# An early-fusion transformer kernel: q, k, v made two images ahead, V transposed four heads at a time, and steps of GpSimd and VectorE put in another order

**Profile.** One profiled execution on the slowest core, in us unless ns is written; L12 is line 12 of the kernel. 1 busy time (PEld: TensorE's weight loads), 2 busy tenths in 40 slices (PEclk: granted clock), 3 DMA queues, 4 the chain that ended last, 5 costly groups with the idle time before them and its releaser, 6 DMA issues. The chain is left out here.

```text
span 6269.0 us, 138221 instructions
## 1 busy us (share of the span) xinstructions
PE 5335.8 (85%) x51650; PEld 3920.4 (63%) x51650; DVE 2795.9 (45%) x5115; ACT 2287.1 (36%) x4908; POOL 1829.5 (29%) x3568
## 2 busy tenths in 40 slices
PE   4788888888888888888888888888868989989666
PEld 3565665656665665656665665666547888878655
DVE  2334333433444333443344333343437666656455
ACT  1333333334333333333333333333333333333233
POOL 1233333333333333333333333333332112111000
PEclk9777777777777777777777777777775555555666
DMA  3333343334333343334333343333232322231121
GB/s 57 48 47 47 49 57 53 46 47 50 60 49 46 48 53 58 46 47 49 60 50 46 47 52 61 46 47 50 46 77 62 73 57 64 60 74 34 59 68 61
DMA packets 727166, 336.36 MB, mean 54 GB/s; under 512 B 580572, under 2 KB 665652, under 8 KB 725452
## 3 DMA queue, kind: packets, MB, share of 16 engines
q1 hardware_dynamic: 726860, 331.79, 32.4%
HBM read 197.34 MB, written 134.25 MB: 53 GB/s over the span
## 5 line engine op out<-in xcount | busy, mean ns | idle before, releaser
L1098 DVE TENSOR_REDUCE nmx<-P 91x3 f32<-91x816 f32 x512 | 512.9, 1002 | 791.3 <-PE P L534 789.8
L575 PE MATMUL P<-hs,w_s 128*128 128x272 f32 x2048 | 819.7, 540 | 0.0
L1126 DVE TENSOR_TENSOR hs<-gl,P 128x544 f32<-128x544 f32 x512 | 369.2, 721 | 871.3 <-PE P L649 574.2
L568 PE MATMUL P<-x,w_s 128*128 128x272 f32 x2048 | 738.0, 493 | 15.3 <-ACT gl L909 15.3
L902 ACT ACTIVATE qs<-P 3x272 bf16<-3x272 f32 x512 | 197.2, 385 | 1140.3 <-PE P L594 1137.2
L909 ACT ACTIVATE gl<-P,vec_s 128x272 f32<-128x272 f32 x1024 | 435.9, 484 | 440.8 <-PE P L568 435.6
L568 PEld LDWEIGHTS P<-x,w_s 128*128 128x128 f32 x2048 | 457.9, 238 | 220.1 <-issue 72.2
L575 PEld LDWEIGHTS P<-hs,w_s 128*128 128x128 f32 x2048 | 479.8, 258 | 106.8 <-issue 27.3
L679 POOL TENSOR_TENSOR nparts<-nmx,ones_s 91x3 bf16<-91x3 f32 x512 | 107.9, 211 | 1412.7 <-DVE nmx L1098 1343.5
L927 ACT ACTIVATE pT<-P 91x816 f32<-91x816 f32 x512 | 433.7, 847 | 152.9 <-PE P L549 137.9
L725 POOL TENSOR_TENSOR rstd<-sd,mhalf_s 91x3 f32<-91x3 f32 (+1 forms) x194 | 194.4, 1002 | 876.6 <-ACT sd L831 876.5
(11 more groups left out here) (200 smaller groups left out, 9219.2 us busy)
## 6 DMA issues: line engine op xcount, KB each, us to landing
kin<-feat_d SPq DMA_DIRECT2D x68, 768.0 KB, 8.9
feat_d<-feat SPq DMA_DIRECT2D x128, 318.5 KB
xb<-in_x SPq DMA_DIRECT2D x64, 429.0 KB, 3.3
qk_d<-parts SPq DMA_DIRECT2D x512, 51.0 KB, 6.9
qs<-qk_d SPq DMA_DIRECT2D x384, 68.0 KB, 2.3
ks<-qk_d SPq DMA_DIRECT2D x384, 68.0 KB, 2.3
feat_d<-feat SPq DMA_DIRECT2D x64, 315.0 KB
rd<-read_d SPq DMA_DIRECT2D x192, 45.5 KB
```

Of the source, the lines that this page charges most:

```text
L568: last = mm(P[:, 2 * (e % 2) + k, 0:L], w1_s[:, e, k * D:(k + 1) * D], x2[:, p, :], start=True, stop=True)
L575: last = mm(P[:, 7, 0:L], w2_s[:, e, k, :], hs[:, e, k, :], start=False, stop=(e == E1 - 1 and k == 1))
L1098: V.tensor_reduce(nmx[:, h % 2, :], P[0:RT, 0:2, 0:3 * HALF].rearrange("p a (t c) -> p t a c", t=3), AX.XY, ALU.max, negate=True).then_inc ...
L1126: V.tensor_tensor(hs[:, e, :, :], gl[:, e % 2, :, :], P[:, 4 + e % 2, 0:L].unsqueeze(1).to_broadcast([128, 2, L]), ALU.mult)\
```

**Timings so far.**

| | before |
|---|---|
| median of three runs | 6270.61 us (6268.81 to 6287.2) |
| profiled execution | 6270.81 us, span 6269.0 us |
| TensorE matmul busy | 5335.8 us, 85% |
| VectorE, ScalarE, GpSimd busy | 45%, 36%, 29% |
| DMA queue of the loads and stores | 32.4% of 16 engines' span |
| mean granted TensorE clock | 0.71 of full speed |

**Computes.**

```python
h = tokens(x, W, b, cls_token, pos_emb)
h = concatenate([h, txt], axis=1)                       # 64 x 272 x 128
# attention on u = layernorm(h), 8 heads of 16
Q, K, V = u @ Wq.T + bq, u @ Wk.T + bk, u @ Wv.T + bv
Q, K, V = (m.reshape(B * H, L, dh) for m in (Q, K, V))  # rows of H*dh, regrouped
attn = softmax(einsum('bqd,bkd->bqk', Q, K) * dh ** -0.5)
context = einsum('bqk,bkd->bqd', attn, V).reshape(B, L, D)
out = context @ Wo.T + bo + u
h = h + (layernorm(out) * gamma + beta)
# experts on xf = layernorm(h)
probs = softmax(xf @ Wr.T + br)
comb = probs where it is one of the two largest of its token, else 0
hid = gelu(einsum('nd,edh->enh', xf, W1) + b1)
o = einsum('enh,ehd->end', hid, W2) + b2
h = h + einsum('ne,end->nd', comb, o)
# then linear attention over the images, and a second expert layer
```

**Change tried.** Q, k and v are made two images ahead rather than one, so the schedule begins two rounds earlier in place of a preamble; `qk_d`, `v_d` and `kept` become double. The patch tokens' addition of the position (`embed`) is the first step of VectorE's round. V is stored whole and loaded with four heads under each other, so that 2 x 3 transposes of 113 rows (`turned`) stand where 24 of 17 rows stood; the second three come after head 1. The biases and the first expert's `down` move ahead of the first `maxima`. The head loads are 6 transfers rather than 12, the first of the round but for x, and the contexts come back before the stores of q and k. On GpSimd the split of q and k runs after heads 5, 6, 7 and the loop rather than at heads 4 to 7; the products and the gates' split move by one head; `keep` gets a second addition. VectorE ranks the gates at steps 3 and 5 rather than 6 and 7. Steps of the expert loop (`second`) move one place later.

```diff
         def schedule(round_):
 
-            for i in range(5):
+            for i in range(-2, 5):
                 round_(i, i % 2)
...
-            def store_v(b):
+            def store_v(b, f):
 
                 sp.wait_ge(v_out, b + 1)
-                for j in range(H):
-                    sp.dma_start(v_d[:, :, j * T:(j + 1) * T],
-                                 qkvT[j * DH:(j + 1) * DH, 2, :].rearrange("d (h t) -> d h t", h=H)).then_inc(v_stored, 16)
-                    if j == 0 and known(b, 2):
-                        sp.wait_ge(den_in, (b - 1) * 16)
-                    if j == 1 and known(b, 2):
...
             def load_heads(b, f):
 
-                sp.wait_ge(v_stored, (b + 1) * 16 * H)
-                sp.dma_start(vd[1:DH + 1, :, :], v_d).then_inc(v_in, 16)
                 sp.wait_ge(qk_stored, (b + 1) * 16 * H)
-                for a, dst in ((0, qs), (1, ks)):
-                    for n, pair in enumerate(PAIRED):
-                        sp.dma_start(dst[n * DH:(n + 1) * DH, f, :, :], qk_d[:, a, pair[a], :, :]).then_inc(qk_in, 16)
-                    if a == 0 and known(b, 2):
-                        sp.wait_ge(wo_mm, b - 1)
+                for row, part, n in GROUPS:
+                    rows = slice(row, row + n * DH)
+                    sp.dma_start(qs[rows, f, :, :], qk_d[f, :, 0, part, :, :].unsqueeze(1).to_broadcast([DH, n, H, L]))\
+                      .then_inc(qk_in, 16)
+                    if row == 0:
+                        sp.wait_ge(v_stored, (b + 1) * 16)
+                    sp.dma_start(ks[rows, f, :, :], qk_d[f, :, 1, 0:n, :, :]).then_inc(qk_in, 16)
+
+            def load_v(b, f):
+
+                if known(b, 1):
+                    sp.wait_ge(v_tr, b * 2)
+                src = v_d[f].rearrange("(j d) (c g t) -> g d c j t", j=H, c=2, g=4)
+                for g in range(4):
+                    sp.dma_start(vd[32 * g + 1:32 * g + DH + 1, :, :].rearrange("d c (j t) -> d c j t", j=H), src[g])\
+                      .then_inc(v_in, 16)
...
                     if there(i + 1):
-                        sp.wait_ge(text_ready, i + 1)
-                        load_text(ahead)
-                    if there(i + 1):
-                        store_v(i + 1)
+                        load_heads(i + 1, 1 - p)
+                        load_v(i + 1, 1 - p)
+                    if there(i + 3):
+                        sp.wait_ge(text_ready, i + 3)
+                        load_text(beyond)
+                    if there(i + 2):
+                        store_v(i + 2, p)
                     if there(i):
                         sp.wait_ge(ctx_out, i * 2 + 1)
-                        if there(i - 1) and not there(i + 1):
-                            sp.wait_ge(den_in, i * 16)
-                            sp.wait_ge(cfm_in, i * 16)
                         store_contexts(0)
-                    if there(i + 1):
-                        store_qk(i + 1)
-                    if there(i):
                         sp.wait_ge(ctx_out, i * 2 + 2)
                         store_contexts(1)
-                    if there(i + 1):
-                        load_heads(i + 1, 1 - p)
-                    if there(i):
-                        if there(i - 1) and not there(i + 1):
-                            sp.wait_ge(wo_mm, i)
                         sp.wait_ge(sum_stored, (i + 1) * 16 * 2)
                         sp.dma_start(den[:, :], sum_d.to_broadcast([H, DH, L])).then_inc(den_in, 16)
                         sp.wait_ge(ctx_stored, (i + 1) * 16 * H)
                         sp.dma_start(cfm[:, :], ctx_d).then_inc(cfm_in, 16)
+                    if there(i + 2):
+                        store_qk(i + 2, p)
...
@@ -481,9 +475,9 @@
                         last = mm(P[0:GATES, 6, s:s + RT], comb_parts[:, t, :, :].rearrange("p c e -> p (c e)"),
                                   ident_h[0:RT, 0:RT], start=True, stop=True)
                     last.then_inc(comb_tr, 1)
-                elif k == 12 and ends:
+                elif k == 13 and ends:
                     pe.wait_ge(ln_y.diag_ready, i)
-                    if known(i, 2):
+                    if there(i - 2):
                         pe.wait_ge(combT_ready, i - 1)
...
+                elif k == 4 and which:
                     pe.wait_ge(ln_b.squared, i)
                     for half in which:
                         last = variance(half)
                     last.then_inc(ln_b.var_mm, 1)
...
+            def turned(b, c):
+
+                if c:
+                    pe.wait_ge(vaug_ready, b * 2 + 1)
+                else:
+                    pe.wait_ge(v_in, (b + 1) * 16 * 4)
+                    if known(b, 1):
+                        pe.wait_ge(ctx_out, b * 2)
+                for t, (k0, nk) in enumerate(KT):
+                    last = nc.tensor.transpose(P[0:nk, 4, 128 * t:128 * t + CTX_ROWS], vd[:, c, k0:k0 + nk],
+                                               ident_s[0:CTX_ROWS, 0:CTX_ROWS])
+                last.then_inc(v_tr, 1)
...
                 def __call__(self, i, p):
                     heads, experts, downs = there(i), there(i - 2), there(i - 3)
                     if heads:
-                        pe.wait_ge(v_in, (i + 1) * 16)
                         if known(i, 3):
                             pe.wait_ge(hs_ready, (i - 2) * E1)
                         pe.wait_ge(max_ready, i * H + 1)
                         scores(i, 1, p)
-
-                        for h in range(H):
-                            for t, (k0, nk) in enumerate(KT):
-                                c = (h * 3 + t) * (DH + 1)
-                                last = nc.tensor.transpose(P[0:nk, 5, c:c + DH + 1], vd[:, h, k0:k0 + nk],
-                                                           ident_s[0:DH + 1, 0:DH + 1])
-                        last.then_inc(v_tr, 1)
-                        pe.wait_ge(vaug_ready, i + 1)
+                        turned(i, 0)
+                    if downs:
+                        biases(i, p)
+                        down(i - 3, 0)
+                    if heads:
                         maxima(i, 0)
...
@@ -626,11 +631,11 @@
                             maxima(i, h + 1)
                         if heads:
                             shifted(i, h, p)
-                        if downs:
-                            if h == 0:
-                                biases(i, p)
-                            down(i - 3, h)
+                        if downs and h + 1 < E1:
+                            down(i - 3, h + 1)
                         first(2 * h + 1, i, p)
+                        if heads and h == 1:
+                            turned(i, 1)
...
-                    if there(i + 2):
-                        tokens(i + 2)
+                    if there(i + 3):
+                        tokens(i + 3)
...
+                if known(b, 2):
+                    pool.wait_ge(h1_ready, b - 1)
+                pool.wait_ge(ln_t.ready, b + 1)
+                tt(xkept[:, p, :], xn1[:, p, :], vec("bo").to_broadcast([128, L]), ALU.add).then_inc(kept_ready, 1)
+                tt(kept[:, p, :], h0[:, p, :], vec("beta").to_broadcast([128, L]), ALU.add).then_inc(kept_ready, 1)
...
@@ -794,29 +794,28 @@
                             maximum_parts(i, h)
                         if h == 0 and there(i - 3):
                             base(i, p)
-                        if h == 1 and there(i + 1):
-                            inverse_deviation(ln_t, i + 2, slice(1, 2))
+                        if h == 1 and there(i + 2):
+                            inverse_deviation(ln_t, i + 3, slice(1, 2))
                         if there(i - 4):
-                            products(h, i - 4, p)
-                        if h == 4 and there(i - 2):
+                            products(h + 1, i - 4, p)
+                        if h == 5 and there(i - 2):
                             split_gates(i - 2)
-                        if h >= 4 and there(i + 1):
-                            split_qk(h - 4, i + 1)
-                        if h == 5 and there(i - 1):
+                        if h == 7 and there(i - 1):
                             inverse_deviation(ln_y, i, slice(0, 1))
+                        if h >= 5 and there(i + 2):
+                            split_qk(h - 5, i + 2)
+                    if there(i + 2):
+                        split_qk(3, i + 2)
                     if there(i - 4):
                         features(i - 4, p)
+                    if there(i + 1):
+                        keep(i + 1, 1 - p)
                     which = halves(i - 1, i - 3)
                     if which:
                         inverse_deviation(ln_b, i, slice(which[0], which[-1] + 1))
-                    if there(i):
-                        keep(i, p)
 
...
@@ -928,10 +929,10 @@
                               P[0:RT, 2:4, 0:3 * HALF].rearrange("p a (t c) -> p a t c", t=3),
```

(163 more changed lines are left out.)

80 lines of the change are left out of this document (36 added, 44 removed).

**Estimate beforehand.** The prediction took TensorE, at a granted clock averaging 0.75, to bound the image stage. Waits 250 us plus clock 335 us minus 10 us for filling gave 575 us less: 5,695 us, between 5,400 and 5,990 us.

**Outcome.** Faster: a run takes 15.8% less time than it did.

The changed kernel takes 5283.57 us (median, 5281.88 to 5291.13) against 6273.38 us for the kernel before on the same chip: a ratio of 0.8421, 95% interval 0.8406 to 0.8437. That is 990 us less, where 575 us were forecast. Nearly all of it lies in the image stage: its last matmuls end at about 4,612 us in the trace before (not at about 4,710, as was said ahead of the forecast) and at 3,626 us after, and the stage behind it begins at 4642.1 and at 3656.1 us, 986 us earlier.

The account below looks back on a forecast made before the run.

Parts of the forecast that it names:

- the clock's term: Image stage: TensorE's average granted clock rises from 0.75 to 0.82, shortening its matmuls; 335 us less.
- the forecast's own formula: Image stage: a higher average clock shortens 708 us busy in 800 to 648; 60 us, over some 4,450 us 335 us.
- short waits alone do not pull the clock down: Stretch with no heads left: clock 0.98 with TensorE busy 62.01 of 70 us; no size of its own.
- The waits' own term: Image stage: waits for patch sum, copy of transposed V and GpSimd at head 4, 369 us, of which 250 us go.
- two filling rounds: Schedule's start: two rounds that fill the pipeline in place of the preamble cost perhaps 10 us.
- The strongest way to the other side: Image stage: chains end too late, q and k splits stall last heads, clock stays 0.75; about 6,310 us; slower 0.05.

**Why the gain was forecast too small.**

**The direction was right and the size was not.** Forecast were 5,695 us with 5,400 as the lower bound; measured were 5283.57 us. The kernel's image stage is bound by TensorE, whose matmuls take 1.13 us in groups of four at a granted clock of 1.00 (2.4 GHz) and 2.12 us at 0.50 (1.2 GHz). The main cause of the gain is that the clock stays up: averaged over the stage it goes from 0.76 to 0.91. TensorE's busy time there falls by 818 us, from 3,996 to 3,177, and its idle time by 168 us, from 616 to 449. Fewer matmuls explain little of the 818: the 24 transposes of V took 1.82 us an image at the upper level and the new six take two times 0.47 us, some 56 us over 64 images. Two groups of 2,048 matmuls with the same work became 310 us shorter.

**The step that failed is the size of the clock's term.** The forecast took one average of the granted clock, 0.75, and let it rise to 0.82, worth 335 us; no row gave the 0.82. Measured in the same stretch of the stage were 0.92, for which the forecast's own formula gives 728 us, and of the busy time some 760 us went apart from the transposes. The trace of the kernel before allowed a closer count. In nearly every round of some 70 us the clock went to 0.50 three times: near the round's start (62 falls of 13.9 us on average), behind a wait of 3.1 us at head 5, counted from 0 (62 of 10.7 us), and in the expert loop (59 of 11.6 us); 2,253 us in all. In the changed kernel only the fall at the start is left (63 of 9.7 us, in a round of some 55 us), with 660 us in all. The same matmuls take about twice as long at the lower level, so the second and third fall together are worth some 680 us, an estimate from their 1,352 us. Nor were these the falls that the forecast had in mind: it took away the waits in front of the first and the second and named none in front of the third, and the second and third went. Its premise that short waits alone do not pull the clock down, read from the stretch without heads, does not carry over to the rest of the stage: in the expert loop of the kernel before the clock falls behind waits of 0.25 and 0.83 us, 1.4 us apart, and in the changed kernel behind waits of 0.41 and 1.83 us, 0.7 us apart.

**The mechanism behind that term is shown.** Six extra matmuls in the wait at head 5 of the kernel before, with nothing else touched, made it faster, 5955.61 us, a ratio of 0.948. The wait for GpSimd was not removed, only filled, and the clock stayed at 1.00 behind it: of 62 falls at that place none was left. In the changed kernel, putting back the order in which VectorE ranks the gates and GpSimd splits the gates, q and k brought the wait of 3.12 us and the fall back and cost 366 us, of which 86 us are idle time and 281 us longer matmuls. The old order of the round's start cost 157 us (48 idle, 103 busy), that of the expert loop 62 us (all of it busy time). The Trainium skill, "TensorE: Matmul & The Clock Gate", section "HAM oscillation — how this bites in real kernels", tells of the same thing for a wait on DMA: it recurs in every tile, the clock falls each time, and the change of clock is paid each time. This trace agrees, for a wait on GpSimd that recurs in every round, with 2.12 against 1.13 us behind it.

**The waits' own term was too large, and in part for a wrong reason.** 250 us were counted; 168 us of idle time went. The forecast said that the larger part of the 228.4 us in which TensorE waits for GpSimd to split the heads' score maxima into parts would go. Of these 196.4 us remain: they left head 5 (193.5 us to 0.5) and stand at heads 1 and 2 (34.4 to 175.3). As the forecast said, the wait for VectorE's addition to the patch tokens (93.3 us to 0.9) and that for the copy of V (47.3 us to none) went. It did not count that the wait for ScalarE's squares would go too (57.7 to 16.7 us), nor that waits would grow elsewhere, for VectorE's diagonal (9.1 to 67.3 us) and for ScalarE's taking of the projections (16.3 to 56.7 us). The wait for GpSimd is nearly as long in all as it was, but without its stand of 3.1 us at head 5 a round has one fall of the clock less: here it mattered where a wait stood.

**Making q, k, v two images ahead was put at nothing.** The forecast left it out of the sum, as the bytes moved stay about the same; what counted was when the loads come. With the new orders of steps alone (ranks and splits, the round's start, the expert loop) put into the kernel before, and q, k, v one image ahead, the ratio to the kernel before was 0.9713: TensorE waited 455.4 us in all for the loads of the next image's heads, 6.49 us in one round shown, because the later splits start the stores, and so the loads, 3.8 us later against the expert loop than before, and TensorE is through that loop 4.0 us sooner (18.5 us rather than 22.5). With everything but the new orders (the lead of two images, the transposes, the order of the transfers and ScalarE's first gelu ahead of the second context copy among it) it was 0.9473. Both together give 0.8421, so 15.8 - 2.9 - 5.3 = 7.6% of the time comes only from the two at once. In the changed kernel, where the loads come from stores of the round before, that wait comes once, 11.8 us at the beginning. This points to the lead as what lets the splits come late and the faster pace last; it was not changed by itself.

**What was small was small.** 10 us were counted for two filling rounds; the first scores start at 57.73 us rather than 60.34, so they cost nothing there. The strongest way to the other side, in which the splits stall the last heads for as long as before and the clock stays at 0.75, did not come: idle times at the last heads are 0.3 to 0.5 us, and the clock is at 0.91.

**What stays open.** What took away the fall of the clock in the expert loop is shown in part. In the kernel before, the two waits in front of it are 0.25 us for ScalarE's first gelu (15.3 us in all) and 0.83 us for its squares; it falls there in 59 of 64 rounds. With all three old orders put back into the changed kernel the clock did not fall there once, with the old order of the expert loop alone it fell in 7 rounds, and in both kernels the wait for the gelu is gone; with the new orders alone the wait for the gelu is there, 15.7 us in all, that for the squares is down to 6.9 us, and it did not fall there either. So taking away one of the two waits seems to be enough in nearly every round. That the earlier gelu does it where the old order is back is argued from these waits, not shown by a run of its own. How much of the 5.3% the lead brings, and how much the transposes and the earlier contexts, is open too.

**What to carry to other kernels.**

Where the granted clock of TensorE moves between its levels, list the falls of one round, the wait in front of each and how long the clock stays down behind it, and price a change by the falls that it takes away: here that was worth several times the idle time. A trial with useless matmuls in one wait tells within one run what that wait costs through the clock, before anything is reordered. And when a stage gets faster, look for the transfer that was just in time at the old pace: with q, k, v one image ahead the new orders lost most of their gain to it.

**What the hardware showed that was not expected.**

More work made the kernel faster: six matmuls of 256 columns, 2.75 us in the round shown, saved 5.2% of the time. The length of an idle time did not by itself tell what followed: behind 0.41 and 1.83 us at the start of a round, 0.7 us apart, the clock went to 0.50 for some 13 us, while behind single idle times of 0.3 to 0.5 us at the last heads of the round before, and of 0.97 us at its end, it stayed at 1.00.
